# A decoder kernel's first stage with x prepared ahead of memory, and its two halves in two PSUM banks

### Which function is being tuned?

```python
def layernorm(x, g, b):
    mu = mean(x); var = mean(square(x - mu))
    return (x - mu) * rsqrt(var + EPS) * g + b
Q = layernorm(x, g_state, b_state) @ Wq.T          # 256 rows a core, 256 -> 8 heads x 128
mn = layernorm(memory, g_mem, b_mem)               # 256 x 128
K, V = mn @ Wk.T, mn @ Wv.T                        # 8 heads x 128
xi = Q
for _ in range(3):
    w = entmax15(einsum(xi, K) * exp(log_beta))    # rows of 256 scores
    xi = einsum(w, V)
x = layernorm(x + xi @ Wo.T)
x = layernorm(x + cross_attention(x, ctx_512))     # 16 heads, low-rank keys
x = layernorm(x + (x @ (weight * scale).T + bias))
```

### Which lines change?

x is loaded first, its statistics and root are taken first, and its turn is TensorE's first job; the turns of x now go tile by tile, each waiting for its own tile of x_hat, and the two column halves go to two PSUM banks (one of them the last bank of the scores). ScalarE copies the first half out, VectorE the second, in a new stage x_half_out. TensorE's order is x_t, mem_t, q 0, k 0, k 1, q 1, k 2, q 2, ... instead of mem_t, x_t, k 0, q 0, k 1, q 1, ...; the first query product waits for the second half only at its second matmul. wq comes in three loads instead of two, the first ahead of wk, and its last job's wait is for the third. The turns of mem_t also wait tile by tile. The warm-up count of the first job (22) stays. VectorE's order of turns has one entry more at the front.

```diff
@@ -62,8 +62,8 @@
 
 def prep_jobs():
 
-    jobs = [("mem_t", 0), ("x_t", 0)]
-    for i in range(PAIRS):
+    jobs = [("x_t", 0), ("mem_t", 0), ("q", 0), ("k", 0)]
+    for i in range(1, PAIRS):
         jobs += [("k", i), ("q", i)]
     jobs += [("v", i) for i in range(4)] + [("kv_t", 0)]
     for half in range(2):
@@ -79,6 +79,8 @@
 
 def prep_banks(n):
 
+    if JOBS[n][0] == "x_t":
+        return EARLY_BANKS[n % 4], SCORE_BANKS[-1]
     if n < FIRST_LATE:
         return (EARLY_BANKS[n % 4],)
     return LATE_BANKS if JOBS[n][0] == "m" else (LATE_BANKS[n % 2],)
@@ -181,8 +183,9 @@
         made = [("prep", n, 0, 0) for n in range(len(JOBS))]
         outs = [[("prep_out", n, 0, 0) for n in range(len(JOBS)) if prep_on_dve(n) == which] for which in (False, True)]
         act = [("beta", 0, 0, 0)] + outs[0]
-        dve = [("stats_mem", 0, 0, 0), ("hat_mem", 0, 0, 0), ("stats_x", 0, 0, 0), ("hat_x", 0, 0, 0)] + outs[1]
-        pool = [("setup", 0, 0, 0), ("root_mem", 0, 0, 0), ("root_x", 0, 0, 0), ("rotate", 0, 0, 0), ("rotate", 1, 0, 0),
+        dve = [("stats_x", 0, 0, 0), ("stats_mem", 0, 0, 0), ("hat_x", 0, 0, 0), ("hat_mem", 0, 0, 0), ("x_half_out", 0, 0, 0)]
+        dve += outs[1]
+        pool = [("setup", 0, 0, 0), ("root_x", 0, 0, 0), ("root_mem", 0, 0, 0), ("rotate", 0, 0, 0), ("rotate", 1, 0, 0),
                 ("ffn_scale", 0, 0, 0)]
         return {"PE": made, "DVE": dve, "ACT": act, "POOL": pool, "SP": [("load", n, 0, 0) for n in range(5)]}
 
@@ -221,10 +224,10 @@
     "SP": "pppppftu",
     "PE": "pppppp00pppp22p313p1ppppp22222020000033333311p111p1pp0000002p2222p23p33331131111pp0000t22t22tt111t1t"
            "tut33u33uututfuututuututuuuf",
-    "DVE": "pppppp000000p0p000002202032020320232121202330103232321120213213213201p0223012320323202323120p0130130"
-           "1013131313213123132311310101022020210202010123010210300320203202032020320210010310303021301301201033"
-           "2132121323213213231001013310313103130130101103102103202100102020120210202112023002320102102120203201"
-           "21001212121312121212121213113131313111313111111t33333333t33333t3333tttttufutfutuufuuutuuttutuuu",
+    "DVE": "ppppppp000000p0p000002202032020320232121202330103232321120213213213201p0223012320323202323120p013013"
+           "0101313131321312313231131010102202021020201012301021030032020320203202032021001031030302130130120103"
+           "3213212132321321323100101331031310313013010110310210320210010202012021020211202300232010210212020320"
+           "121001212121312121212121213113131313111313111111t33333333t33333t3333tttttufutfutuufuuutuuttutuuu",
     "ACT": "ppppp00pp0p2233p22110223p321223232p00p1002233300330122313101p22p11p33p0000231230022p12p30322p3330112"
            "12111p2203030120221p223311t1331tt333t3t3uututuuutufu",
     "POOL": "ppp0213ppp02310231ttfuuttufu",
...
@@ -496,9 +500,8 @@
                 if kind == "mem_t":
                     ins_ = nc.scalar.activation(mem_t[:, :], bank[:, 0:MEM], ACT.Identity, scale=gm_col, bias=bm_col)
                 elif kind == "x_t":
-                    for t in range(CT):
-                        ins_ = nc.scalar.activation(x_t[:, t, :], halves(prep_bank(n))[:, t, :], ACT.Identity,
-                                                    scale=g_col[:, t:t + 1], bias=b_col[:, t:t + 1])
+                    ins_ = nc.scalar.activation(x_t[:, 0, :], halves(prep_banks(n)[0])[:, 0, :], ACT.Identity,
+                                                scale=g_col[:, 0:1], bias=b_col[:, 0:1])
                 elif kind == "k":
                     eng.wait_ge(beta_ready, 2)
                     for h in (2 * i, 2 * i + 1):
@@ -555,10 +558,9 @@
                                                    ALU.mult)._wait_ge(step, 6).then_inc(step, 1)
 
                     for t in range(2):
-                        ins_ = nc.vector.tensor_scalar(hat[:, t, :], source[:, t, :], mv[:, 2 * n + t, 0:1],
-                                                       norm_rstd[:, 2 * n + t:2 * n + t + 1], ALU.subtract, ALU.mult)._wait_ge(
-                                                           step, 7)
-                    ins_.then_inc(ready, 1)
+                        nc.vector.tensor_scalar(hat[:, t, :], source[:, t, :], mv[:, 2 * n + t, 0:1],
+                                                norm_rstd[:, 2 * n + t:2 * n + t + 1], ALU.subtract, ALU.mult)._wait_ge(
+                                                    step, 7).then_inc(ready, 1)
 
                 return row_statistics, root, normalise
 
@@ -570,13 +572,14 @@
                 def load(n):
                     if n == 0:
                         first, rest = slice(0, 2 * P), slice(2 * P, HEADS * P)
+                        sp.dma_start(x[:, :, :], ins["x"]).then_inc(ld_x, 16)
                         sp.dma_start(mem[:, :, :], ins["mem"]).then_inc(ld_mem, 16)
                         sp.dma_start(consts[:, :], ins["consts"]).then_inc(ld_consts, 16)
-                        sp.dma_start(x[:, :, :], ins["x"]).then_inc(ld_x, 16)
+                        sp.dma_start(wq[:, 0:1, :, :], ins["wq"][:, 0:1, :, :]).then_inc(ld_wq[0], 16)
                         sp.dma_start(wk[:, first], ins["wk"][:, first]).then_inc(ld_wk[0], 16)
-                        sp.dma_start(wq[:, 0:1, :, :], ins["wq"][:, 0:1, :, :]).then_inc(ld_wq[0], 16)
                         sp.dma_start(wk[:, rest], ins["wk"][:, rest]).then_inc(ld_wk[1], 16)
-                        sp.dma_start(wq[:, 1:PAIRS, :, :], ins["wq"][:, 1:PAIRS, :, :]).then_inc(ld_wq[1], 16)
+                        sp.dma_start(wq[:, 1:2, :, :], ins["wq"][:, 1:2, :, :]).then_inc(ld_wq[1], 16)
+                        sp.dma_start(wq[:, 2:PAIRS, :, :], ins["wq"][:, 2:PAIRS, :, :]).then_inc(ld_wq[2], 16)
                         sp.dma_start(wv[:, :], ins["wv"]).then_inc(ld_wv, 16)
                         sp.dma_start(kv_in[:, :, :, :], ins["kv"]).then_inc(ld_kv, 16)
                         sp.dma_start(tables[:, :], ins["tables"]).then_inc(ld_tables, 16)
@@ -866,6 +869,10 @@
                         mem_statistics(dve, ld_mem)
                     elif stage == "stats_x":
                         x_statistics(dve, ld_x)
+                    elif stage == "x_half_out":
+                        at = JOB_NO["x_t", 0]
+                        nc.vector.tensor_scalar(x_t[:, 1, :], halves(prep_banks(at)[1])[:, 0, :], g_col[:, 1:2], b_col[:, 1:2],
+                                                ALU.mult, ALU.add)._wait_ge(prep_filled, at + 1).then_inc(x_half, 1)
                     elif stage == "hat_mem":
                         mem_normalise(dve, mem_hat)
                     elif stage == "hat_x":
@@ -992,6 +999,8 @@
                         d, (stage, s, e, q) = used[bank]
                         if d == "p":
                             pe.wait_ge(prep_emptied[prep_on_dve(s)], prep_outs(s))
+                            if JOBS[s][0] == "x_t":
+                                pe.wait_ge(x_half, 1)
                         elif d == "f":
                             pe.wait_ge(flag_step, 5)
                         elif d in "tu":
@@ -1175,15 +1184,15 @@
                         bank_free(one_of, "p", what)
                     keep_warm(number, "p", what)
                     if kind == "mem_t":
-                        pe.wait_ge(mem_ready, 1)
+                        for t in range(NT):
+                            ins_ = transpose(bank[:, P * t:P * (t + 1)], mem_hat[:, t, :], ident)._wait_ge(mem_ready, t + 1)
+                    elif kind == "x_t":
                         pe.wait_ge(ld_consts, 16)
-                        for t in range(NT):
-                            ins_ = transpose(bank[:, P * t:P * (t + 1)], mem_hat[:, t, :], ident)
-                    elif kind == "x_t":
-                        pe.wait_ge(x_ready, 1)
-                        for t in range(CT):
-                            for j in range(TILES):
-                                ins_ = transpose(quarters(number)[:, TILES * t + j, :], x_hat[:, j, P * t:P * (t + 1)], ident)
+                        for j in range(TILES):
+                            for t in range(CT):
+                                ins_ = transpose(quarters(prep_banks(n)[t])[:, j, :], x_hat[:, j, P * t:P * (t + 1)], ident)
+                                if t == 0:
+                                    ins_._wait_ge(x_ready, j + 1)
                     elif kind == "k":
                         emptied_of(pe, "mem_t", 0)
                         pe.wait_ge(ld_wk[i > 0], 16)
@@ -1192,9 +1201,11 @@
                                           stop=True)
                     elif kind == "q":
                         emptied_of(pe, "x_t", 0)
-                        pe.wait_ge(ld_wq[i > 0], 16)
+                        pe.wait_ge(ld_wq[min(i, 2)], 16)
                         for h in range(2):
                             for t in range(CT):
+                                if i == 0 and (h, t) == (0, 1):
```

(6 more changed lines are left out.)

### What does the profiler show before the change?

One profiled execution on the slowest core, in us unless ns is written; L12 is line 12 of the kernel. 1 busy time (PEld: TensorE's weight loads), 2 busy tenths in 40 slices (PEclk: granted clock), 3 DMA queues, 4 the chain that ended last, 5 costly groups with the idle time before them and its releaser, 6 DMA issues.

```text
span 168.2 us, 3370 instructions; the slowest of 8 cores (167.0 to 168.2 us)
## 1 busy us (share of the span) xinstructions
PE 138.5 (82%) x1045; PEld 115.7 (69%) x1045; DVE 137.8 (82%) x595; ACT 94.8 (56%) x222; POOL 18.1 (11%) x63
## 2 busy tenths in 40 slices
PE   6969998802999897888989989897999979969630
PEld 6948885401769676746879879876798958847510
DVE  1623689999999999999999999999987982885350
ACT  3050345583597967798696975797855722322000
POOL 2300000058000010000000000100010120030110
PEclk9999999985599999999999999999999999999997
DMA  3999999930052000700000060000000000000011
GB/s 63 245 281 334 325 293 209 226 136 2 0 168 88 0 0 4 183 4 2 4 0 0 16 238 4 0 0 0 0 4 4 2 0 4 0 0 4 0 39 39
DMA packets 3239, 12.28 MB, mean 73 GB/s; under 512 B 368, under 2 KB 1136, under 8 KB 2288
## 3 DMA queue, kind: packets, MB, share of 16 engines
q1 hardware_dynamic: 3216, 12.00, 25.2%
HBM read 11.74 MB, written 0.26 MB: 71 GB/s over the span
## 4 chain that ended last, share of the span: by engine, by line
DVE 48%; PE 31%; ACT 8%; issue 7%; POOL 1%; DMA 1%; DVEq 0%; ACTq 0%; POOLq 0%
DVE moments L739 17%; DVE top L707 6%; PE banks L1060 5%; DVE resid L731 5%; PE banks L1098 4%; PE banks L1047 3%; ACT resid L630 3%; PE banks L1078 3%; PE banks L1198 2%; PE banks L1038 2%; PE banks L1145 2%; PE banks L1244 2%; PE banks L1023 2%; ACT resid L623 2%; DMA mem<-mem_dram 1%
## 5 line engine op out<-in xcount | busy, mean ns | idle before, releaser
L739 DVE BATCH_NORM_STATS2 moments<-resid 128x6 f32<-128x512 f32 x72 | 48.2, 691 | 1.8 <-ACT resid L623 0.9
L630 ACT ACTIVATE resid<-resid,neg_u 128x256 f32<-128x256 f32 x84 | 36.7, 505 | 13.4 <-DVE neg_u L770 9.7
L1060 PE MATMUL banks<-weights_t,v 128*128 128x128 f32 x192 | 25.1, 279 | 3.0 <-ACT weights_t L639 2.7
L1060 PEld LDWEIGHTS banks<-weights_t,v 128*128 128x128 f32 x192 | 23.0, 191 | 5.1 <-ACT weights_t L639 4.7
L623 ACT ACTIVATE resid<-banks,neg_low 128x256 f32<-128x256 f32 x48 | 19.0, 480 | 8.3 <-DVE neg_low L725 8.3
L707 DVE MAX8 top<-banks 128x8 f32<-128x256 f32 x48 | 17.8, 415 | 1.9 <-PE banks L1038 1.9
L731 DVE TENSOR_SCALAR resid<-resid,neg_u 128x256 f32<-128x256 f32 x60 | 18.0, 345 | 0.1
L1047 PE MATMUL banks<-consts,resid 128*128 128x128 f32 x96 | 14.5, 280 | 3.3 <-DVE resid L731 3.1
L1038 PE MATMUL banks<-k_t,xi_t 128*128 128x256 f32 x64 | 16.2, 387 | 0.6 <-ACT xi_t L643 0.5
L1047 PEld LDWEIGHTS banks<-consts,resid 128*128 128x128 f32 x96 | 10.6, 141 | 7.3 <-DVE resid L731 5.6
L639 ACT ACTIVATE weights_t<-banks 128x512 f32<-128x512 f32 x24 | 13.9, 594 | 2.5 <-PE banks L1047 2.3
(11 more groups left out here) (131 smaller groups left out, 224.6 us busy)
## 6 DMA issues: line engine op xcount, KB each, us to landing
xwo<-xwo_dram SPq DMA_DIRECT2D x2, 1024.0 KB, 10.5
xwq<-xwq_dram SPq DMA_DIRECT2D x2, 1024.0 KB, 15.8
kcq<-kcq_dram SPq DMA_DIRECT2D x2, 768.0 KB, 14.9
wo<-wo_dram SPq DMA_DIRECT2D x1, 1024.0 KB, 13.7
wq<-wq_dram SPq DMA_DIRECT2D x1, 768.0 KB, 8.6
wqr<-wqr_dram SPq DMA_DIRECT2D x1, 768.0 KB, 20.3
wv<-wv_dram SPq DMA_DIRECT2D x1, 512.0 KB, 10.6
kckv<-kckv_dram SPq DMA_DIRECT2D x1, 512.0 KB, 19.0
```

What stands on the lines that cost most here:

```text
L630: ins_ = nc.scalar.activation(by_head(resid, j)[:, h, :], by_head(resid0, j)[:, h, :], ACT.Relu, bias=neg_u[:, j, h:h + 1])._wait_ge(w.sol ...
L739: ins_ = nc.vector.bn_stats(moments[:, j, 2 * k:2 * k + 2, :].rearrange("p h m -> p (h m)"), r.rearrange("p h n -> p n h"))._wait_ge(there ...
L1060: ins_ = matmul(quarters(bank)[:, h % 2, :], v[:, t, P * h:P * (h + 1)], weights_t[:, j, h, P * t:P * (t + 1)], start=(t == 0), stop=(t == ...
```

### How long did it take before?

| | |
|---|---|
| time before, median of 3 runs | 170.81 us (170.31 to 172.66) |
| profiled execution, its own time | 169.78 us |
| span of its slowest core | 168.2 us (all cores 167.0 to 168.2) |
| busy share of the span | PE 82%, PEld 69%, DVE 82%, ACT 56%, POOL 11% |
| the chain that ended last, by engine | DVE 48%, PE 31%, ACT 8%, issue 7% |
| granted clock, 0 to 30 us | 1.00 |
| granted clock, 30 to 50 us | 0.74 |
| granted clock, 50 to 150 us | 1.00 |
| mem (128 KB): issued, then landed | 1.06 us, 2.3 us later |
| x (256 KB): issued, then landed | 1.97 us, 3.8 us later |
| wq of the first pair (256 KB) | 2.91 us, 4.3 us later |
| rest of wk (384 KB) | 3.38 us, 5.5 us later |
| rest of wq (768 KB) | 3.85 us, 8.6 us later |

### Did it help?

The edit saved 0.55% of the run time.

The changed kernel takes 170.11 us (median of 20 executions), the kernel before 170.94 us (20 executions beside it); the ratio is 0.9945, 95% interval 0.9927 to 0.9963, so 0.94 us less, between 0.63 and 1.25 us. In a second series of executions, beside the kernel before again, the ratio was 0.9906 (0.9871 to 0.9942). Some executions of most kernels are slower, with a lowered granted clock on some cores, and these two ratios compare the others.

What follows compares the result with a forecast made beforehand. Bound: a serial start until the first scores, then a chain through VectorE. 1.95 us gained less 0.86 us gives about 1.1 us, 0.9 us of it kept: 170.8 - 0.9 = 169.9 us, range 169.0 to 171.1 us.

Steps and rivals of the forecast that it cites:

- The start is a serial path that ends in x: Before the first scores: x, last input ready at 9.61 us, sets the start; loaded first, x_hat is there near 7.6 us.
- x is turned from about 8.3 us, at the end of the warm-up: TensorE's start: x_hat is ready under the warm-up's end, so x is turned from about 8.3 us in 0.63 us.
- The query product starts near 9.8 us: TensorE's first query product: starts near 9.8 us instead of 11.76 us, with halves copied side by side; 1.95 us gained.
- The key product comes back behind the query product and costs its 0.86 us: TensorE before the first scores: the first key product, which filled the wait for x_t, now follows the query product, costing 0.86 us.
- First scores 1.1 us earlier: At the first scores: net of the query product's gain and the key product's cost, they come about 1.1 us earlier.
- Nothing further back gains, and most of 1.1 us reaches the end with a little lost: Behind the first scores: nothing is reordered, most of 1.1 us reaches the end, a little lost to waits; 0.9 us taken.
- The way to a slower kernel, a longer stretch of reduced clock: Later work: TensorE's slow stretch catches more products, eats the gain and another microsecond, 171.8 us; no chance of its own given.

### Why was the prediction right in its total, and where two of its steps missed?

The main cause of the 0.94 us is the earlier start. With x loaded, normalised and turned ahead of memory the first query product begins 1.57 us earlier (11.74 to 10.17 us, means of 8 cores), and VectorE reads the first scores 0.68 us earlier (17.20 to 16.52 us). With memory put first again, and the two banks and the query product first kept, the query product began at 11.18 us, and even the three cores whose TensorE kept its full clock up to there read their first scores only at 17.44 us and took 168.4 us in all, as the kernel before does (168.42 us). The second part, 0.30 us, is a pause of VectorE near 24 us that is gone once one more instruction stands ahead of it, as the change happens to put there. Of the sum, 0.98 us, 0.85 us is left at the last output row, against a measured gain of 0.94 us with an interval from 0.63 to 1.25 us. In a second series of executions the gain was larger (1.32 us a core), and what makes up the difference is open.

The forecast was 169.9 us, range 169.0 to 171.1; the kernel took 170.11 us, and the gain was forecast at 0.9 us. That the total agrees this well is luck: an overestimate of 0.4 us at the first scores and 0.3 us that was not foreseen nearly cancel.

- **The start is a serial path that ends in x.** Right. x_hat, ready at 9.60 us before, is ready at 7.65 us; 7.6 us was forecast, from 3.6 us of work behind a landing near 4 us (x landed at 3.9 to 4.4 us).
- **x is turned from about 8.3 us, at the end of the warm-up.** The mechanism was right and the size was off: 8.58 us on the mean and 9.14 us on the slowest core. The 44 warm-up matmuls end anywhere from 8.08 to 9.49 us, core by core, and I had read one core. Before, this spread was hidden behind x_hat: with 18 instead of 22 warm-up products the kernel before kept its time (0.9987 of it). Now it is the limit: the same edit turned x 0.95 us earlier in the changed kernel.
- **The query product starts near 9.8 us.** It was 10.17 us: 0.28 us from the warm-up, and on two of eight cores its weights landed last (it waited for them until 10.29 and 9.93 us). That wait had no term in the sum. In the trace of before the weights had landed 4.3 us after their issue at 2.91 us on the core that was read, but took 6.7 to 7.1 us on four others, hidden behind x. Where the weights were there, the way from turn to query product took 1.52 us, as the 1.5 us of the forecast; with both halves left to ScalarE it took 1.98 us.
- **The key product comes back behind the query product and costs its 0.86 us.** Right. From the query product to the first score product it takes 5.29 us instead of 4.39 us, 0.90 us more. With the key product in front again the first scores came 0.4 us later, since memory's copy leaves ScalarE last.
- **First scores 1.1 us earlier.** This is the term that was mis-sized: it was 0.68 us, the 1.57 us gained at the query product less the 0.90 us given back behind it, where 1.95 less 0.86 us was forecast.
- **Nothing further back gains, and most of 1.1 us reaches the end with a little lost.** This step failed. The kernel before pauses VectorE for 0.33 us between step_more and delta near 24 us, on every core; the changed kernel doesn't. One memset of no use, put into the kernel before, removed the pause (0.03 us left) and took a core from 168.42 to 167.94 us. The row of the pause stands in the trace of before, in the work of the engine that bounds the kernel. The other half of the step, that most of what is gained early reaches the end, held: 0.85 of 0.98 us.
- **The way to a slower kernel, a longer stretch of reduced clock.** It did not come about in the changed kernel: the granted clock from 30 to 50 us is 0.74 on six cores and 0.83 on two, where it was 0.74 on all eight. The danger of the clock lay elsewhere: four edits of the changed kernel's start ran with cores at a granted 0.81 in 28 of 29 executions, which took 181.5 to 184.3 us.

Left open: why the pause hangs on how many instructions stand ahead of it, and why neighbouring edits lose the clock.

### What carries over to other kernels?

Before a chain is shortened, ask what ran hidden beside it and ends next: here a warm-up of fixed count, whose end differs by 1.4 us from core to core, took over from x. Read the same milestones on all cores, not on the slowest one alone, and look for short pauses of the bounding engine that nothing explains, as any edit may move them in or out. Time an edit of the start over many executions: with the warm-up cut from 22 to 18 products the changed kernel turned x 0.95 us earlier in the trace, and all 6 of its executions had cores at a lowered clock and took some 182 us.

### What did the runs show of the hardware that I had not expected?

**A pause tied to the number of instructions ahead of it.** VectorE stood still for 0.33 to 0.34 us before one instruction near 24 us in the kernel before and in its edit with a shorter warm-up (16 of 16 cores), and not in the kernel before with one more VectorE instruction (0 of 8 cores), nor in six profiles of the changed kernel and its edits (0 of 48 cores). No semaphore explains it. Loading of code is a guess; no run shows it.

**An early lull can be followed by half the clock.** With memory first and the query product first, 5 of 8 cores fell to a granted 0.50 (1.2 GHz) between 11 and 12 us and stayed there until 14 us or longer. Core 1 was one of them: TensorE was busy there for 0.41 and 0.35 us of the two stretches 9 to 10 and 10 to 11 us. The changed kernel met this on one core of a second profiled execution, where the weights of the first query product came late (0.10 and 0.44 us busy). The lull alone does not decide it: core 7 of the kernel with memory first was busy for 0.32 and 0.44 us of the same two stretches and kept 1.00. So did all 8 cores of the kernel before with the shorter warm-up, core 0 of which was busy for 0.11 us between 8 and 10 us.

**The warm-up runs at two rates while the granted clock reads 1.00 throughout.** On core 0 after, it goes through 6 or 7 matmuls a us until 7 us and 11 from 8 us on; on core 7 before, the faster rate begins between 5 and 6 us. That is why its end spreads. The Trainium skill (TensorE: Matmul & The Clock Gate, What's actually happening) says that the array starts at 1.2 GHz, that activity releases it, and that the number of slow matmuls varies between runs. The two rates and their spread agree with that; the granted clock of the profile, 1.00 from the start, does not show it.

**A third level, 0.81, and some kernels meet it nearly always.** On one chip, beside executions of the kernel before, two or more cores fell to a granted 0.81 for the rest of the kernel in 7 of 8 executions with memory first, 8 of 8 with both halves of x in one bank and copied by ScalarE alone, 6 of 6 with 18 warm-up products in the changed kernel, and 7 of 7 with the key product first. It was 2 of 13 with the changed kernel itself (and 1 of 20 in the first series), 2 of 38 with the kernel before, 0 of 12 with one more VectorE instruction, and 0 of 11 with the shorter warm-up in the kernel before. Such executions take 181.3 to 184.5 us. In the profiled executions that show it the fall comes between 4 and 16 us, and it is always on whole pairs of cores (0 and 1, 2 and 3, 4 and 5, 6 and 7). The Trainium skill (the same page, Seeing it yourself) tells of a peak-current limiter that takes a whole die to 13/16 of the clock once three of its cores run dense matmuls. The level of 0.81 agrees with 13/16, but here single pairs fell while the other pair of the die kept 0.92 to 0.97, so the measurement decides against a whole die. What in the four edits sets it off isn't known: no run isolates it.
